# Local attention by groups of four heads, without the row maximum, ahead of a routed FFN

### What does this kernel compute?

```python
qkv = x @ W_attn + b_attn
scores = einsum('bhtd,bhsd->bhts', q, k) / 8
scores = where(causal & (j >= i - 256), scores, -inf)
out = einsum('bhts,bhsd->bhtd', softmax(scores), v)
x = layernorm(x + out @ W_proj + b_proj)

e = argmax(x @ Wr.T)
y = gelu(x @ W1[e] + b1[e]) @ Wo + bo + x
x = layernorm(x + layernorm(y, eps=1e-12))
```

### Which lines change?

- The heads are taken in groups of four. Each step (score matmuls, mask add, exponential, sum, transposes, copies, value matmuls) is done for the whole group before the next step starts, and the scores of group G+1 come behind the values of group G in TensorE's order.
- The row maximum is gone: the exponential is taken of the masked score itself. The row's sum comes from a VectorE reduction instead of the exponential's accumulator.
- Transposed probabilities are copied two heads at a time. The value matmuls of a group go side by side into half a bank and are copied out together. The reciprocal of all 16 sums and the scaling by it are done once per tile.
- The K and Q blocks go to four banks, shared with the scores; all eight evictions wait for the last matmul of the eight blocks.
- Masks and two bias rows are bf16 and are loaded by GpSimd's queue under a semaphore of their own. The halo's x goes to unused slots of `stream`.

```diff
-    t_masks = asb("masks_sb", [128, 3 * W3], F32)
+    t_masks = asb("masks_sb", [128, 3 * W3], BF16)
...
-    p_kq = [apsal("p_kq0", [128, 128], F32), apsal("p_kq1", [128, 128], F32)]
-    p_sc = [apsal("p_sc0", [128, W3], F32), apsal("p_sc1", [128, W3], F32)]
+    p_sc4 = [apsal(f"p_sc4_{i}", [128, 512], F32) for i in range(4)]
...
     for v in range(3):
-        setup_dma("sync", lambda e, v=v: e.dma_start(
+        setup_dma("gpsimd", lambda e, v=v: e.dma_start(
...
+        for fc in range(NKC):
             qdst = t_q[:, fc * 128:(fc + 1) * 128]
-            ew = [tok_kq_mm[(tq, "q", fc)]]
+            ew = [tok_kq_mm[(tq, "q", NKC - 1)]]
...
-        for h in range(NH + 1):
+        for G in range(4):
+            g2 = G % 2
...
+                for hloc in range(4):
+                    h = G * 4 + hloc
+                    fc, r0 = h // 2, (h % 2) * 64
+                    for kr in range(3):
+                        ks = (tq - 2 + kr) % 3
+                        last = eng.matmul(
+                            p_sc4[hloc][:, kr * 128:(kr + 1) * 128],
+                            t_q[r0:r0 + 64, fc * 128:(fc + 1) * 128],
+                            t_kring[r0:r0 + 64, ks * C + fc * 128: ks * C + (fc + 1) * 128],
+                            start=True, stop=True)
...
+            sw = [tok_qev[(tq, NKC - 1)]]
+            if G >= 1:
+                sw.append(tok_mask[(tt, G - 1)])
...
+            for hloc in range(4):
+                mwh = list(mw) if hloc == 0 else []
+                tok_mask[(tt, G)] = S("vector", lambda e, hloc=hloc, mvar=mvar:
+                    e.tensor_tensor(
+                        t_scf[:, hloc * W3:(hloc + 1) * W3],
+                        p_sc4[hloc][:, 0:W3],
+                        t_masks[:, mvar * W3:(mvar + 1) * W3], op=ALU.add),
+                    waits=mwh + ([tok_exp[(tt, G - 1)]] if hloc == 0 and G >= 1 else []))
+            for hloc in range(4):
+                ew = [tok_mask[(tt, G)]]
+                if hloc == 0 and pk in tok_red:
+                    ew += [tok_red[pk], tok_ptpe[pk + (1,)]]
+                tok_exp[(tt, G)] = S("scalar", lambda e, hloc=hloc, pbuf=pbuf: e.activation(
+                    pbuf[:, hloc * W3:(hloc + 1) * W3],
+                    t_scf[:, hloc * W3:(hloc + 1) * W3], AF.Exp), waits=ew)
+            for hloc in range(4):
+                tok_red[(tt, G)] = S("vector", lambda e, G=G, hloc=hloc, pbuf=pbuf:
+                    e.reduce_sum(t_den[:, G * 4 + hloc:G * 4 + hloc + 1],
+                                 pbuf[:, hloc * W3:(hloc + 1) * W3], axis=AX.X),
+                    waits=[tok_exp[(tt, G)]])
...
+            for sub in range(2):
+                def mk_pt(eng, pbuf=pbuf, sub=sub):
...
+                tok_ptpe[(tt, G, sub)] = S("tensor", mk_pt,
+                                           waits=[tok_exp[(tt, G)], trb_ev[1]])
...
+                tok_ptev[(tt, G, sub)] = S("vector", lambda e, ptdst=ptdst: e.tensor_copy(
+                    ptdst, p_trb[:, 0:768]), waits=ew)
+                trb_ev[1] = tok_ptev[(tt, G, sub)]
...
+            tok_aoev[(tt, G)] = S("vector", lambda e, G=G: e.tensor_copy(
+                t_ao[:, G * 256:(G + 1) * 256],
+                p_misc[:, (G % 2) * 256:(G % 2 + 1) * 256]),
+                waits=[tok_av[(tt, G, 3)]])
...
+        tok_recip[tt] = S("vector", lambda e: e.reciprocal(t_rden[:], t_den[:]),
+                          waits=[tok_red[(tt, 3)]])
...
+        tok_normao[tt] = S("vector", lambda e: e.tensor_tensor(
+            t_aon[:].rearrange("p (h d) -> p h d", h=16),
+            t_ao[:].rearrange("p (h d) -> p h d", h=16),
+            t_rden[:].rearrange("p h -> p h ()").broadcast_to([128, NH, HD]),
+            op=ALU.mult), waits=nw)
```

More of the change, by code:

```diff
@@ L132, in build_program @@
     q_b1c = sem("q_b1c")
+    q_gsetup = sem("q_gsetup")
     q_xrel = [sem(f"q_xrel{i}") for i in range(4)]
@@ L146, in build_program @@
     t_vring = asb("vring", [128, 3 * C], BF16)
-    t_masks = asb("masks_sb", [128, 3 * W3], F32)
-    t_bvbc = asb("bv_bc", [128, C], F32)
-    t_bpbc = asb("bp_bc", [128, C], F32)
-    t_xhalo = asb("xhalo", [128, 2 * C], F32)
+    t_masks = asb("masks_sb", [128, 3 * W3], BF16)
+    t_bvbc = asb("bv_bc", [128, C], BF16)
+    t_bpbc = asb("bp_bc", [128, C], BF16)
     t_xc = asb("xc", [128, 2 * C], BF16)
@@ L153, in build_program @@
     t_q = asb("qtile", [128, C], BF16)
-    t_scf = asb("scf", [128, 2 * W3], F32)
-    t_prob = asb("prob", [128, 2 * W3], BF16)
-    t_probT = asb("probT", [128, 2 * W3], BF16)
+    t_scf = asb("scf", [128, 4 * W3], F32)
+    t_prob = asb("prob", [128, 2 * 4 * W3], BF16)
+    t_probT = asb("probT", [128, 2 * 4 * W3], BF16)
     t_ao = asb("attn_out", [128, C], BF16)
+    t_aon = asb("attn_out_n", [128, C], BF16)
     t_aoT = asb("attn_outT", [128, C], BF16)
-    t_nmx = asb("negmax", [128, NH], F32)
     t_den = asb("den", [128, NH], F32)
@@ L182, in build_program @@
     n_setup = [0]
+    n_gsetup = [0]
     def setup_dma(engname, fn):
-        S(engname, lambda e, fn=fn: fn(e).then_inc(q_setup, 16))
-        n_setup[0] += 16
+        if engname == "gpsimd":
+            S(engname, lambda e, fn=fn: fn(e).then_inc(q_gsetup, 16))
+            n_gsetup[0] += 16
+        else:
+            S(engname, lambda e, fn=fn: fn(e).then_inc(q_setup, 16))
+            n_setup[0] += 16
     setup_dma("sync", lambda e: e.dma_start(t_identb[:], ident_bf))
@@ L198, in bcast_src @@
         return bass.AP(dap.tensor, off, [[0, 128], [1, n]])
-    setup_dma("sync", lambda e: e.dma_start(t_bvbc[:], bcast_src(d_ba, 2048, C)))
-    setup_dma("sync", lambda e: e.dma_start(t_bpbc[:], bcast_src(d_bp, 0, C)))
+    setup_dma("gpsimd", lambda e: e.dma_start(t_bvbc[:], bcast_src(d_ba, 2048, C)))
+    setup_dma("gpsimd", lambda e: e.dma_start(t_bpbc[:], bcast_src(d_bp, 0, C)))
     setup_dma("sync", lambda e: e.dma_start(t_bo[:], bcast_src(d_bo, 0, C)))
@@ L230, in build_program @@
     w_setup = (q_setup, SETUP_TOTAL)
+    w_gsetup = (q_gsetup, n_gsetup[0])
     w_wsetup = (q_wsetup, n_wsetup[0])
@@ L244, in build_program @@
     tok_v_mm = {}
-    tok_sc = {}
-    tok_maskTT = {}
+    tok_scg = {}
+    tok_mask = {}
     tok_exp = {}
+    tok_red = {}
     tok_recip = {}
-    tok_probT_pe = {}
-    tok_probT_ev = {}
+    tok_ptpe = {}
+    tok_ptev = {}
     tok_av = {}
-    tok_norm = {}
+    tok_aoev = {}
+    tok_normao = {}
     tok_aoT_pe = {}
@@ L270, in build_program @@
         xw = (q_x[qi], nx_load[qi])
-        dst = stream[:, tt * C:(tt + 1) * C] if tq >= 2 else t_xhalo[:, tq * C:(tq + 1) * C]
+        dst = (stream[:, tt * C:(tt + 1) * C] if tq >= 2
+               else stream[:, (14 + tq) * C:(15 + tq) * C])
         lw = [tok_cast[tq - 6]] if tq - 6 >= 0 else []
+        if tq >= 16:
+            lw.append(tok_cast[tq - 16])
         S("sync", lambda e, dst=dst, tq=tq, qi=qi: e.dma_start(
@@ L299, in build_program, with mk_k @@
         for fc in range(NKC):
-            bank = p_kq[fc % 2]
-            def mk_k(eng, fc=fc, bank=bank, xTbuf=xTbuf):
+            def mk_k(eng, fc=fc, xTbuf=xTbuf):
                 last = None
@@ L304, in mk_k @@
                     last = eng.matmul(
-                        bank[:],
+                        p_sc4[fc % 4][:, (fc // 4) * 128:(fc // 4 + 1) * 128],
                         t_wab[:, kc * 3 * C + C + fc * 128: kc * 3 * C + C + (fc + 1) * 128],
@@ L310, in build_program @@
             kw = [tok_trE[tq], w_wsetup]
[L311 to L316, removed]
+            if fc == 0:
+                if tq >= 3:
+                    kw.append(tok_mask[(tq - 3, 3)])
+                elif tq >= 1:
+                    kw.append(tok_kev[(tq - 1, NKC - 1)])
             tok_kq_mm[(tq, "k", fc)] = S("tensor", mk_k, waits=kw)
+        for fc in range(NKC):
             kdst = t_kring[:, kslot * C + fc * 128: kslot * C + (fc + 1) * 128]
-            ew = [tok_kq_mm[(tq, "k", fc)], w_setup]
+            ew = [tok_kq_mm[(tq, "k", NKC - 1)], w_setup]
             if tq - 1 >= 2:
                 ew.append(tok_heads_last_pe[tq - 1])
-            tok_kev[(tq, fc)] = S("scalar", lambda e, kdst=kdst, bank=bank, fc=fc:
-                                  e.activation(kdst, bank[:], AF.Identity,
+            tok_kev[(tq, fc)] = S("scalar", lambda e, kdst=kdst, fc=fc:
+                                  e.activation(kdst, p_sc4[fc % 4][:, (fc // 4) * 128:(fc // 4 + 1) * 128],
+                                               AF.Identity,
                                                bias=t_bqk[:, 8 + fc:9 + fc]), waits=ew)
@@ L342, in build_program @@
             vdst = t_vring[:, kslot * C + vh * 512: kslot * C + (vh + 1) * 512]
-            ew = [tok_v_mm[(tq, vh)], w_setup]
+            ew = [tok_v_mm[(tq, vh)], w_setup, w_gsetup]
             if tq - 1 >= 2:
@@ L354, in build_program, with mk_q @@
         for fc in range(NKC):
-            bank = p_kq[fc % 2]
-            def mk_q(eng, fc=fc, bank=bank, xTbuf=xTbuf):
```

(119 more changed lines are left out.)

### What did one profiled run look like?

The page is one execution under the profiler, slowest core; times in us unless marked ns, Lnnn a source line. Parts: engine busy times, 40 slices in busy tenths (PEclk is TensorE's granted clock), DMA queues, the critical chain, the costliest instruction groups (busy, mean ns, idle before and its releaser), DMA issues.

```text
span 4447.7 us, 44319 instructions; the slowest of 8 cores (4421.0 to 4447.7 us)
## 1 busy us (share of the span) xinstructions
PE 2785.7 (63%) x15024; PEld 1400.9 (31%) x15024; DVE 1709.2 (38%) x2984; ACT 1029.1 (23%) x1927; POOL 326.2 (7%) x612
## 2 busy tenths in 40 slices
PE   0433333343333333334399999998639999999964
PEld 0222221222222222222144444443214444444422
DVE  0233333333333333333344444443653444444456
ACT  0211111111111111111133334332003434334300
POOL 0000000000000000000111111111011111111100
PEclk9855555555555555555699999999869999999987
DMA  6011011101110011110654444444137444444411
GB/s 120 1 10 10 10 10 10 6 9 5 10 10 10 10 10 10 10 9 6 97 83 76 76 77 77 77 79 77 38 77 113 76 76 76 76 76 76 76 48 43
DMA packets 137801, 205.58 MB, mean 46 GB/s; under 512 B 49904, under 2 KB 50416, under 8 KB 137584
## 3 DMA queue, kind: packets, MB, share of 16 engines
q0 software_dynamic: 87552, 163.62, 22.4%
q1 hardware_dynamic: 16752, 39.02, 6.9%
q10 hardware_dynamic: 33280, 0.13, 0.4%
HBM read 349.51 MB, written 16.79 MB: 82 GB/s over the span
## 4 chain that ended last, share of the span: by engine, by line
PE 41%; DVE 6%; DMA 3%; issue 2%; ACT 0%; POOL 0%; DVEq 0%; SPq 0%; ACTq 0%; POOLq 0%
PE p_i L711 40%; DMA xrel<-x_scratch 1%; DVE y L843 1%; DVE stat L845 1%; DVE stat L837 1%; DMA ring<-w 1%; PE p_y L801 1%; DVE ct L841 1%; DMA ring<-wo 0%; DVE y L857 0%; DVE y L859 0%; DVE y L869 0%; DVE y L872 0%; DMA xrb<-x_scratch 0%; DVE y L820 0%
## 5 line engine op out<-in xcount | busy, mean ns | idle before, releaser
L711 PE MATMUL p_i<-xTg,ring 128*128 128x512 bf16 x8192 | 1773.8, 380 | 28.7 <-DMA ring<-w 28.7
L758 DVE COPY_PREDICATED stream<-eq,gelu 128x512 bf16<-128x512 uint8 x1024 | 711.7, 695 | 1082.8 <-ACT gelu L748 1082.8
L711 PEld LDWEIGHTS p_i<-xTg,ring 128*128 128x128 bf16 x8192 | 802.7, 98 | 999.4 <-issue 39.9
L748 ACT ACTIVATE gelu<-p_i,b1cols 128x512 bf16<-128x512 f32 x1024 | 703.4, 687 | 1062.3 <-PE p_i L711 1059.3
L455 PE MATMUL p_misc<-vring,probT 128*128 128x64 bf16 x768 | 81.6, 230 | 605.1 <-DVE probT L448 605.1
L693 POOL DMA_DIRECT2D ring<-w x512 | 275.1, 613 | 1328.6 <-PE p_i L711 1320.8
L801 PE MATMUL p_y<-ring,stream 128*128 128x512 bf16 x1024 | 251.9, 412 | 135.2 <-DVE y L820 105.3
L420 ACT ACTIVATE prob<-scf,negmax 128x384 bf16<-128x384 f32 x256 | 157.2, 614 | 706.9 <-DVE negmax L410 706.9
L285 PE MATMUL p_tra<-identb,xc 128*128 128x128 bf16 x144 | 17.4, 297 | 459.1 <-ACT xc L280 459.1
L455 PEld LDWEIGHTS p_misc<-vring,probT 128*128 128x128 bf16 x768 | 48.0, 111 | 664.4 <-issue 664.4
L801 PEld LDWEIGHTS p_y<-ring,stream 128*128 128x128 bf16 x1024 | 105.9, 104 | 281.2 <-issue 180.4
(11 more groups left out here) (72 smaller groups left out, 1699.2 us busy)
## 6 DMA issues: line engine op xcount, KB each, us to landing
ring<-w POOLq DMA_DIRECT2D x512, 256.0 KB, 9.1
ring<-wo POOLq DMA_DIRECT2D x64, 256.0 KB, 7.9
stream<-x_ext SPq DMA_DIRECT2D x16, 512.0 KB, 18.3
x_scratch<-stream SPq DMA_DIRECT2D x16, 512.0 KB, 2.7
xrel<-x_scratch SPq DMA_DIRECT2D x16, 512.0 KB, 4.0
out<-ct SPq DMA_DIRECT2D x16, 512.0 KB, 2.9
wab<-w_attn POOLq DMA_DIRECT2D x8, 768.0 KB, 30.6
xrb<-x_scratch POOLq DMA_DIRECT2D x16, 256.0 KB, 5.2
```

Of the source, the lines that this page charges most:

```text
L711: last = eng.matmul(bank[:], t_ring[:, s2 * 1024 + icl * 128: s2 * 1024 + (icl + 1) * 128], t_xTg[:, kc * 1024 + ps2 * 512: kc * 1024 + (p ...
L748: e.activation(gbuf, bank[:], AF.Gelu, bias=t_b1c[:, icg * 8 + eix: icg * 8 + eix + 1]),
L758: e.copy_predicated(accsl, eqbuf[:, ps2 * 512:(ps2 + 1) * 512], gbuf), waits=sw)
```

### How fast was the old version?

| what | value |
|---|---|
| time, median of 3 runs (lowest to highest) | 4474.1 us (4445.83 to 4527.14) |
| profiled execution: time, and span of the slowest core | 4449.53 us, 4447.7 us |
| first activation of the first tile (x cast, L280) | at 135.29 us |
| one attention tile, logits copy (L569) to the next one | 1000.56 to 1123.94 us |
| in it: x load issued, x cast starts | at 1002.16 us, at 1020.73 us |
| granted TensorE clock, 1000 to 1500 us / 2150 to 4447 us | 0.58 / 0.94 |
| busy, 1000 to 1500 us: PE, DVE, ACT | 182.91, 171.21, 74.58 us |
| one head's bursts: scores (L386), transposes (L436), values (L455) | 0.50, 0.50, 0.32 us |
| transposed probabilities' copy, 128x384 (L448); 128x1024 copy (L295) | 358 ns, 691 ns |
| elementwise add of 128x1024 f32 (L514) | 1.23 us |

### What was predicted before the run?

The prediction took attention to be bound by serial hand-overs, with no engine full. Per tile, 59.4 less 44.8 (groups), 2 (normalisation) and 2.5 (query evictions) saves 10.1 us; sixteen tiles save 160 us, giving 4305 us, range 4235 to 4390 us.

### Did it help?

The kernel now needs 6.2% less time.

The kernel takes 4169.65 us (median of 10 runs, 4163.52 to 4326.0), against 4446.95 us (10 runs, 4443.87 to 4723.39) for the kernel before in the same comparison: 277 us less, a ratio of 0.9385 with a 95% interval of 0.9345 to 0.9424. In the profiled run the slowest core's span is 4155.8 us.

A forecast was written before the change was run, and what follows sets the result against it.

The forecast's parts named there:

- the time inside a tile is a chain of hand-overs: Attention stage: no engine is full; heads chain through TensorE, VectorE and ScalarE, 59.4 us a tile, about 3.6 us a head.
- the sums cost what the maximum cost: Softmax in each head: the row sum replacing the row maximum has the same width and is priced alike.
- A group at 11.2 us: Four heads in the attention stage: all steps sum to 11.2 us; four groups take 44.8, with no overlap between groups.
- The forecast of 160 us off: Whole kernel: each tile loses 10.1 us, all on the path, so sixteen tiles give 160 us.
- The twelve score matmuls: Start of each group: the score matmuls were estimated at 1.5 us from the table's bursts.
- Four exponentials: Within a group: four exponentials cost 2.2 us, with the profile's single one at 614 ns.
- The last half of the value matmuls: End of each group: this part was estimated at 0.65 us from the table's bursts.
- the second transposes: Within a group: estimated at 0.9 us from the table's bursts.
- The scaling behind the last group at 2 us: End of each tile: the normalisation behind the last group adds about 2 us.
- The query evictions at 2.5 us: Before a tile's first scores: eight evictions no longer overlap their matmuls; less some 0.5 us of waits, about 2.5 us added.
- start and expert stage stay: Outside attention: the start, with its first activation at 135 us, and the expert stage stay as they are.
- hand-overs within a group might cost 0.3 us more each: Strongest opposing case, in serial groups: a group over 14 us, a tile 2 to 3 us longer, about 4520 us.

### Why was the prediction right in its direction and wrong in its size?

The main cause: the 16 heads of a tile were one serial chain of 3.63 us a head, and the change runs that chain for four heads at a time and without the maximum, 9.47 us instead of 14.52 us for four heads. In the tiles read, heads take 39.7 us instead of 59.4 us, and the attention stage lost 284.6 of its 2106.6 us. The parts were measured:

| four heads | us | 64 groups |
|---|---|---|
| kernel before | 14.52 | |
| grouped, same softmax arithmetic | 11.37 | -202 us |
| and without the maximum | 9.07 | -147 us |
| and with VectorE's sums in place of the exponential's accumulator (the change) | 9.47 | +26 us |

The row of the grouping holds what comes with it, such as the bf16 masks (adds of 551 ns for 558) and the other PSUM banks, which weren't run apart. The rows come to -323 us; the stage gained 285 us, and the rest, 38 us or 2.4 us a tile, was paid back. The tile read shows 1.8 us at the query evictions and 0.5 us behind the heads (39.7 us, where 59.4 us less four times 5.05 gives 39.2), but also 0.6 us won at its K blocks (5.74 us after 6.32); where the rest lies in the other tiles wasn't followed.

What made that chain so long was an order. Before, VectorE had each head's reciprocal, which waits for that head's exponential, in front of the copy of the previous head's transposed probabilities. In the trace of the kernel before:

```profile
1045.81 0.50 PE L436 MATMUL p_trb<-identb,prob 128*128 128x128 bf16 x3
1045.99 0.56 DVE L406 TENSOR_TENSOR scf<-p_sc,masks_sb 128x384 f32<-128x384 f32 x1
1046.65 0.55 DVE L410 TENSOR_REDUCE negmax<-scf 128x1 f32<-128x384 f32 x1
...
1049.62 0.56 DVE L406 TENSOR_TENSOR scf<-p_sc,masks_sb 128x384 f32<-128x384 f32 x1
```

The transposes for the next copy were over at 1046.31 us, and the copy began at 1048.26, 1.95 us later, behind a reciprocal that ScalarE released. With nothing changed but the reciprocal moved behind the copy, the copy still waited 0.80 us, for the mask add and the maximum ahead of it; the other 1.15 us were the reciprocal's. A head then took 2.48 us instead of 3.63, again 1.15 us less, and the kernel 4188.7 us, a ratio of 0.9372 to the kernel before, where the whole change has 0.9385. The Trainium skill, "TensorE: Matmul & The Clock Gate", section "Architectural detail: the array is 16× 32×32, not 1× 128×128", calls the queues of ScalarE and VectorE strict FIFO (first in, first out); the traces agree: in the kernel before, the copy started 0.10 us after the start of the reciprocal ahead of it, and with the reciprocal moved, 0.47 us after the start of the maximum ahead of it. Grouping and reordering don't add: with the maximum kept and the reciprocals taken out of the ungrouped loop the kernel took 4221 us, less than the grouped kernel with the maximum, 4287.5 us. With four reciprocals put back into each group it stayed at 4283.3 us. Whether the reordered loop without the maximum is faster still wasn't tried.

The changed kernel has a smaller hold-up of the same kind. In the group read, the first transposes were over at 1033.87 us (0.80 us from 1033.07), but their copy began at 1034.88, 1.01 us later, behind the four sums ahead of it in VectorE's order. With the sums out and the exponentials summing their rows again, the copy followed its transposes by 0.10 us. What moving the sums behind the copies would give wasn't tried.

Point by point:

- **That the time inside a tile is a chain of hand-overs, and that grouping shortens it.** Right as far as it goes: the engines' busy times in the stage fell by 90 to 111 us, the stage by 285. But the prediction took the chain's length for the price of its hand-overs, and doesn't name the reciprocal, on which 1.15 of the 3.63 us a head hung. How much of the 3.15 us that grouping alone takes off four heads is that wait, and how much hand-overs and bursts, no run separates.
- **That the sums cost what the maximum cost, so the exchange brings nothing.** Half right. The instructions cost the same (545 and 553 ns), and 1.93 us for four of either. But a maximum in a group is worth 2.30 us, 1.91 for itself and 0.39 because without it the exponentials lose their bias operand and get shorter; and the sums cost only 0.40 us against the accumulator, for the first 0.80 us of transposes run beside them and ScalarE is spared its accumulator reads.
- **A group at 11.2 us.** This is the step that failed, by the size of its terms: it was 9.4 us, and 1.8 us in 64 groups are 115 of the missing microseconds. The forecast of 160 us off and the 277 us measured lie 117 us apart. The time itself was missed by 135 us: 4305 us and 160 us make a base of 4465 us, which the prediction doesn't derive (from the median of 4474.1 us it would have been 4314), and the base was 4446.95 us in the comparison. Three terms hold most of it. The twelve score matmuls were put at 1.5 us and took 0.83. Four exponentials were put at 2.2 us, from the 614 ns of the kernel before, and took 1.76. The last half of the value matmuls was put at 0.65 and took 0.48, and the next scores started 0.41 us behind its start. Together these are 1.35 of the 1.8 us. Masks (2.1 against 1.95), sums (2.0 against 1.93), copies (1.1 against 1.11), the second transposes (0.9 against 0.80) and hand-overs (0.75 against 0.63) were close.
- **The scaling behind the last group at 2 us.** Close: from the end of the last values at 1056.60 to the transposes at 1058.77 it is 2.2 us.
- **The query evictions at 2.5 us.** Too much: from the first query matmul to the first scores it was 4.64 us (1034.76 to 1039.40) and is 6.46 us (1012.61 to 1019.07), 1.8 us more.
- **That start and expert stage stay.** Right: the first cast of x started at 135.3 us and at 134.5 us, and behind the last logits come 2341.1 us and 2333.8 us.
- **That hand-overs within a group might cost 0.3 us more each and make it slower.** Not so: from masks to exponentials (1031.07 to 1031.16) and from exponentials to sums (1032.92 to 1033.03) it is about 0.1 us. The sum was off as well: 0.3 us on each of the seven hand-overs make a group 13.3 us, not over 14, and a tile still shorter than before.

The exponential's term could have been split. The Trainium skill, "ScalarE: Activation LUTs", section "What ACT_TABLE_LOAD costs", gives an activation 186 ns and 0.833 ns an element, 93 ns more for a per-partition pointer operand, and an overlap of 93 ns between activations that follow each other. This case agrees: 614 ns with the bias, 512 ns without, and 1.76 us for four in a row, which is 512 ns and three steps of 416 ns.

### What carries over to other kernels?

In a loop that starts one step before the last one is done, look on each engine that takes its instructions in order for one that waits for the newest stage and stands ahead of another whose input is long ready; here one small reciprocal in the wrong place cost 1.15 us a head, as much as a restructuring gained. Grouping a serial chain by n pays each hand-over and each burst's fixed part once, but price the bursts from rows in which several of them run back to back, not from n single ones. Before taking an operation out, add up what goes with it on the other engines, such as a bias operand.

### What did the runs show of the hardware that was not expected?

- An exponential of 128x384 takes 614 ns with the row maximum as its bias and 512 ns without. With accumulator but no bias it took 0.51 to 0.52 us (grouped) and 0.52 us (ungrouped), so the bias makes the difference, not the accumulator, which has a read of 0.19 us of its own.
- At a granted clock of 0.50 (the level of 1.2 GHz), twelve score matmuls in one burst took 0.83 us, where three took 0.50: 0.04 us for each further one, while six transposes, also 128 columns wide, took 0.80. In the first group of the tile read, at a granted clock of 1.00 (2.4 GHz), the twelve took 0.52 us. The heads of a group lie by turns in partitions 0 to 63 and 64 to 127. The Trainium skill, "TensorE: Matmul & The Clock Gate", section "Why this matters for your kernels", says that matmuls of small depth, sliced there by 32 partitions, run concurrently in distinct row groups; the 0.04 us fit that, but no run here kept all heads in one half, so the cause is open.
- In the profiled run after, loads of x landed in 18.0 and 18.1 us (median) on cores 0 and 1 and in 10.3 to 11.9 us on the six others, whose attention stages ended at 1690.5 (core 5) to 1755.5 us against 1820.8 and 1822.0. Before, all eight cores had 17.5 to 18.3 us. Perhaps cores that fell out of step with the others were served faster; that wasn't tried, and the cause is open. The slowest core sets the time, and its loads took 18.3 us before and 18.1 us after, so this is no part of the 277 us.
